# Attention stages of a two-layer transformer kernel: a stack ring of 8 units, a new order of work on five engines, and causal clearing moved to GpSimd

## The chip, the cores and the metric

The kernel runs on one core of a Trainium2 chip. The metric is the device time of one execution in microseconds (us). The core has TensorE (matmuls, in the profile PE, its weight loads PEld), VectorE (DVE), ScalarE (ACT), GpSimd (POOL) and SyncE (SP), whose queue issues most DMAs here.

## The reference

The input is 32 sequences of 256 tokens with 128 features. Two layers follow each other, each of an attention and a mixture of experts; every attention has 16 heads of width 8.

```
att = einsum('bhte,bhse->bhts', xw, x_h) / sqrt(d); att = softmax(att)      # layer 0: plain
o = einsum('bhts,bhsd->bhtd', att, vx) ...; o @ out_w.T + out_b
...
scores = einsum('bhqd,bhkd->bhqk', q, k) / sqrt(8)                          # inside layer 0's second part
scores = where(tril(ones), scores, -inf); attn = softmax(scores)            # causal
out = einsum('bhqk,bhkd->bhqd', attn, v) ... @ Wo.T
...
attn = softmax(einsum('bhnc,bhmc->bhnm', rms_norm(q), rms_norm(k)) * scale) # layer 1: plain
out = attn @ v ... @ Wproj + bproj
```

Between the attentions stand projections, layer statistics, a top-1 expert choice over 4 experts and one with capacity over 8. The change touches none of them.

## The kernel before, in words

The program is a chain of blocks with a barrier between them. Three of them are `attend`: "plain" (148 to 620 us of the span), "causal" (876 to 1376 us) and "plain" again (1852 to 2322 us).

`attend` works through 64 **units**. A unit is half a sequence's heads: 8 heads as `UP` = 4 pairs `p`; two units make a sequence, here called a **pair of steps**, an even step (`k` even) and an odd step. For each unit `u`:

- SP loads query and key stacks and values from memory by 5 DMAs (`load`, L703 and L706) into a ring of 4 units.
- First pass, `scores1` (TensorE, L759 plain, L757 causal): 4 matmuls for each p into one of two PSUM places `max_ring`. In the causal stage two more matmuls (L764) add a mask of -1e30. VectorE takes the negative row maxima (`maxima`, L934). GpSimd splits them in two bf16 parts (L1010, L1013), TensorE turns them (`turn_max`, L793), ScalarE copies them (`rows`, L1025), and SP carries them by 2 DMAs (`bring_max`, L714) into two more rows of the query stack.
- Second pass, `scores2` (L824, causal mask L829): keys by queries, with the maximum already subtracted, into one of two places `exp_ring`. ScalarE takes the exponential (`exps`, L1033).
- `values` (L841, 16 instructions in the trace) multiplies probabilities and values, with a column of ones for the sum; once for p = 0, 1 and once for p = 2, 3. ScalarE copies the result (`keep_values`, L1041).
- Once in a pair of steps: `turn_values` (L856) into `max_ring[0]`, `normalize` (L947, L952) on VectorE, `turn_heads` (L866), `keep_heads` (L1049), `output` (L876) and `add_output` (L961), `moments` (L95).

The engines run their own instruction streams in order, and semaphores tie them. In step `u` TensorE does second pass and values of unit u, the first pass of unit u+2 (VectorE its maxima), and `turn_max` of unit u+1. A group of `scores1` may start only when its place is free: `place_for_scores1` waits for the maxima that read it last (`s_read`), for `normalize` (`t_read`) or `add_output` (`added`). The second pass of unit u waits at p = 0 for the DMAs of `bring_max` (`mrow_in`). In SP's queue the load of unit u+3 stands ahead of `bring_max` of unit u+1, and waits for the values of unit u-1.

## Time and profile before

| | |
|---|---|
| median of 3 runs | 2623.66 us (2622.31 to 2623.76) |
| the profiled execution | 2623.76 us, its span 2622.0 us |
| TensorE busy over the span | 1958.3 us, 75% |
| VectorE | 1616.4 us, 62% |
| ScalarE | 1352.2 us, 52% |
| GpSimd | 593.8 us, 23% |
| mean granted TensorE clock | 0.857 of 2.4 GHz |

Busy shares are means over stages with different limits, so each stage is to be read by itself. A matmul's own duration holds its way through the array; how fast groups follow each other is read from their starts.

### The profile page before, as it was taken

How to read it: one execution, taken by the hardware profiler on the slowest of the kernel's cores; microseconds unless marked ns; L12 is line 12 of the kernel's file. 1: busy time of each engine (PE TensorE's matmuls, PEld its weight loads, DVE VectorE, ACT ScalarE, POOL GpSimd, SP SyncE). 2: the span in 40 equal slices, each digit the busy share in tenths (PEclk: the TensorE clock that was granted, in tenths of full speed). 3: DMA queues.
4: the chain of work that ended last, by engine and by line, in shares of the span. 5: the costliest groups of instructions: out<-in, count | busy, mean ns of one | idle time of the engine just before them, and what ended most of it. 6: DMA issues, size and time to landing. Idle time of an engine off the chain costs nothing. (4 is left out here: it accounts for less than half of the span.)

```text
span 2622.0 us, 58755 instructions
## 1 busy us (share of the span) xinstructions
PE 1958.3 (75%) x18220; PEld 1177.3 (45%) x18220; DVE 1616.4 (62%) x3058; ACT 1352.2 (52%) x2447; POOL 593.8 (23%) x975
## 2 busy tenths in 40 slices
PE   4747888885579799999985189466478788863697
PEld 3414434443457344444445178333234344443586
DVE  7547777776956466666654123499577777745132
ACT  3537777774323355555551034277477777741243
POOL 5510000001433100000004635233100000017344
PEclk8569999998955699999995589787699999975799
DMA  6842222231434322222211267366322222222342
GB/s 193 262 128 91 90 93 94 90 96 59 128 105 140 101 66 65 64 64 63 63 38 57 93 215 239 104 199 199 109 66 71 67 67 71 66 87 95 109 124 58
DMA packets 350422, 274.48 MB, mean 105 GB/s; under 512 B 86707, under 2 KB 299599, under 8 KB 350336
## 3 DMA queue, kind: packets, MB, share of 16 engines
q1 hardware_dynamic: 339008, 248.40, 31.6%
q0 software_dynamic: 11328, 25.04, 2.7%
q8 instruction: 41, 0.67, 0.1%
q14 instruction: 45, 0.37, 0.0%
HBM read 142.03 MB, written 132.47 MB: 105 GB/s over the span
## 5 line engine op out<-in xcount | busy, mean ns | idle before, releaser
L934 DVE TENSOR_REDUCE plain_neg<-plain_max 128x4 f32<-128x1024 f32 x512 | 609.1, 1221 | 164.3 <-PE plain_max L759 164.1
L1033 ACT ACTIVATE plain_prob<-plain_exp 128x1024 f32<-128x1024 f32 x512 | 515.5, 1022 | 211.8 <-PE plain_exp L824 210.9
L934 DVE TENSOR_REDUCE causal_neg<-causal_max 128x6 f32<-128x768 f32 x256 | 245.5, 959 | 129.4 <-PE causal_max L764 125.1
L841 PE MATMUL plain_exp<-plain_prob,plain_vst 128*9 128x256 f32 x4096 | 274.1, 386 | 41.1 <-ACT plain_prob L1033 41.0
L1033 ACT ACTIVATE causal_prob<-causal_exp 128x768 f32<-128x768 f32 x256 | 207.4, 811 | 187.8 <-PE causal_exp L829 187.8
L759 PE MATMUL plain_max<-kept_kst,kept_qst 48*128 48x256 bf16 x2048 | 206.2, 281 | 109.3 <-DMA plain_vst<-v_rows 66.2
L824 PE MATMUL plain_exp<-kept_qst,kept_kst 50*128 50x256 bf16 x2048 | 201.1, 274 | 58.4 <-DMA kept_qst<-plain_mrow 55.8
L1010 POOL TENSOR_TENSOR plain_msp<-plain_neg,plain_nil 128x16 bf16<-128x16 f32 x128 | 28.3, 221 | 839.4 <-DVE plain_neg L934 839.4
L759 PEld LDWEIGHTS plain_max<-kept_kst,kept_qst 48*128 48x128 bf16 x2048 | 66.8, 95 | 217.7 <-DMA plain_vst<-v_rows 69.1
L841 PEld LDWEIGHTS plain_exp<-plain_prob,plain_vst 128*9 128x9 f32 x4096 | 87.3, 90 | 157.7 <-ACT plain_prob L1033 75.4
L824 PEld LDWEIGHTS plain_exp<-kept_qst,kept_kst 50*128 50x128 bf16 x2048 | 85.1, 95 | 120.4 <-issue 95.0
L1409 DVE TENSOR_SCALAR e_hid<-e_h,e_wx 128x256 f32<-128x256 f32 x70 | 30.7, 479 | 152.6 <-PE e_h L1437 152.6
L1849 DVE TENSOR_SCALAR e_hid<-e_h,e_b 128x256 f32<-128x256 f32 x80 | 35.0, 479 | 140.4 <-PE e_h L1878 140.4
L1010 POOL TENSOR_TENSOR causal_msp<-causal_neg,causal_nil 128x16 bf16<-128x16 f32 x64 | 14.1, 221 | 444.3 <-DVE causal_neg L939 444.3
L841 PE MATMUL causal_exp<-causal_prob,causal_vst 128*9 128x256 f32 (+1 forms) x2048 | 107.9, 328 | 1.8 <-ACT causal_prob L1033 1.8
L1041 ACT ACTIVATE plain_usb<-plain_exp 128x256 f32<-128x256 f32 x256 | 95.0, 371 | 24.4 <-PE plain_exp L841 20.9
L764 PE MATMUL causal_max<-kept_mask_qk,kept_ident 128*128 128x256 bf16 x512 | 102.8, 283 | 0.0
L1747 POOL DMA_INDIRECT out<-e_res,e_tok x80 | 78.2, 978 | 103.6 <-DVE e_res L1835 90.8
L829 PE MATMUL causal_exp<-kept_mask_kq,kept_ident 128*128 128x256 bf16 x512 | 101.0, 279 | 0.0
L757 PE MATMUL causal_max<-kept_kst,kept_qst 48*128 48x128 bf16 (+1 forms) x1024 | 88.6, 252 | 15.6 <-DMA causal_vst<-v_rows 12.7
L1326 POOL DMA_INDIRECT joined<-e_res,e_tok x70 | 68.4, 978 | 94.7 <-DVE e_res L1399 83.4
L824 PE MATMUL causal_exp<-kept_qst,kept_kst 50*128 50x256 bf16 (+1 forms) x1024 | 87.2, 249 | 2.2 <-DMA kept_qst<-causal_mrow 2.1
(306 smaller groups left out, 3848.1 us busy)
## 6 DMA issues: line engine op xcount, KB each, us to landing
kept_qst<-qk_stacks SPq DMA_DIRECT2D x384, 96.0 KB, 2.3
kept_kst<-qk_stacks SPq DMA_DIRECT2D x384, 96.0 KB, 2.3
e_wx<-w_experts SPq DMA_DIRECT2D x35, 514.5 KB, 4.0
slots<-plain_empty SPq DMA_DIRECT2D x16, 645.0 KB
e_tok<-slots SPq DMA_DIRECT2D x40, 258.0 KB, 2.8
plain_vst<-v_rows SPq DMA_DIRECT2D x128, 72.0 KB, 2.4
e_tok<-places SPq DMA_DIRECT2D x35, 258.0 KB, 3.0
qk_stacks<-plain_parts SPq DMA_DIRECT2D x64, 128.0 KB, 2.0
```

The source lines that it names most:

```text
L757: nc.tensor.matmul(out, q, kst[rows, k, p, 0:(t + 1) * P], start=t == 0, stop=False)
L759: i = nc.tensor.matmul(place[:, x, t * T:(t + 1) * T], q, kst[rows, k, p, :], start=True, stop=True)
L764: i = nc.tensor.matmul(out, m.ident16[:, :], m.mask_qk[:, :, :], start=False, stop=True)
L824: i = nc.tensor.matmul(out, key, qst[rows, k, p, q0:T], start=kt == 0 or not causal, stop=not causal)
L829: i = nc.tensor.matmul(out, m.ident16[:, :], m.mask_kq[:, :, :], start=False, stop=True)
L841: i = nc.tensor.matmul(place[32 * g:32 * g + VW, q0:T], vst[:, k, kt, h, :], prob[:, h // 2, h % 2, T * kt:T * kt + T - q0], start=kt == 0 ...
L934: nc.vector.tensor_reduce(neg[:, k % 2, :, :, p].rearrange("p t x -> p x t"), scores, AX.X, ALU.max, negate=True).then_inc(s_read, 1)
L1010: nc.gpsimd.tensor_tensor(hi, n_, nil[:, :].rearrange("p (t q) -> p t q", t=TT * 2), ALU.add)\
L1033: nc.scalar.activation(prob[:, p, :, :], exp_ring[(0, 0, 1, 1)[p]][:, :, 0:SW], ACT.Exp, scale=SCALE)\
L1041: nc.scalar.activation(usb[:, 2 * (k % 2) + qd, :], exp_ring[qd][:, 0, 0:T], ACT.Copy).then_inc(u_out, 1)
L1326: nc.gpsimd.indirect_dma_start(out=m.joined, out_offset=bass.IndirectOffsetOnAxis(ap=tok[:, i % R, t, NUMBER:ROW].bitcast(u32), axis=0), i ...
L1747: nc.gpsimd.indirect_dma_start(out=out_rows, out_offset=bass.IndirectOffsetOnAxis(ap=tok[:, i % R, t, NUMBER:ROW].bitcast(u32), axis=0), i ...
```

## The change

In all three `attend` stages: the ring of stacks has 8 units in place of 4, and 5 units are loaded ahead; a load waits for the values of unit u-3, and `bring_max` stands ahead of the load in SP's queue. The loop body has 8 steps, and runs 6 times in place of 14. Odd steps use the places of `max_ring` as 1, 0, 1, 0 in place of 1, 0, 1, 1; `output` writes to `max_ring[1]`; `normalize` is one piece; `turn_heads` moves from the odd step to the even one. `turn_max` is given the tile position (0, 0) and another bank. On ScalarE `keep_values` of the unit before goes ahead of `rows`.

In the causal stage: the second pass has no mask. GpSimd instead writes zeros over the probabilities above the diagonal (`clear_later`, for each p one 1-element `tensor_tensor` and one `affine_select` over 128x512 f32), and `values` waits for this (`masked`) in place of the exponential. The first pass's mask is added by 4 matmuls that use 64 rows each, in place of 2 of 128 rows.

```diff
-    RING = 4
+    RING = 8
+    BATCHES = RING // 2
+    LEAD = 5
...
-        prob = sb("prob", [P, UP, 2, SW])
+        prob = sb("prob", [P, UP, 2, TT * T])
+        gate = sb("gate", [P, UP])
...
-            return (0, 1, 1, 0)[p] if k % 2 == 0 else (1, 0, 1, 1)[p]
+            return (0, 1, 1, 0)[p] if k % 2 == 0 else (1, 0, 1, 0)[p]
...
-                if has_unit(j, k, 3):
-                    if past(s):
-                        sp.wait_ge(pv_done, s * 2)
-                    load(j + (k + 3) // RING, (k + 3) % RING)
                 if has_unit(j, k, 1):
                     bring_max(j + (k + 1) // RING, (k + 1) % RING)
-                if clears and k == 3:
-                    clear_slots(j)
+                if has_unit(j, k, LEAD):
+                    if past(s - 2):
+                        sp.wait_ge(pv_done, s * 2 - 4)
+                    load(j + (k + LEAD) // RING, (k + LEAD) % RING)
+                if clears and k % 4 == 3:
+                    clear_slots(j * (RING // 4) + k // 4)
...
-                    for x in range(2):
-                        out = place[:, x, :].rearrange("p (t c) -> p t c", t=2)[:, :, 0:P]
-                        i = nc.tensor.matmul(out, m.ident16[:, :], m.mask_qk[:, :, :], start=False, stop=True)
+                    for part, c0 in enumerate((0, HALF)):
+                        for x in range(2):
+                            rows = slice(HALF * x, HALF * x + HALF)
+                            out = place[:, x, :].rearrange("p (t c) -> p t c", t=2)[:, :, c0:P]
+                            i = nc.tensor.matmul(out, m.pick[rows, part, :], m.mask_qk[rows, :, 0:P - c0],
+                                                 start=False, stop=part == 1)
                 i.then_inc(s_ready, 1)
...
 
-                s, u = j * RING + k, (j * RING + k) + 2
+                u = (j * RING + k) + 2
                 if k % 2 == 0:
-                    if p == 0 and has_output(*((j, k - 1) if k else (j - 1, RING - 1))):
-                        pe.wait_ge(added, j * 2 + k // 2 - 1)
-                    elif p == 0:
-                        if past(u * UP - 2):
-                            pe.wait_ge(s_read, u * UP - 2)
-                    elif p == 1:
-                        if past(u * UP):
-                            pe.wait_ge(s_read, u * UP)
-                    elif p == 2:
-                        pe.wait_ge(s_read, u * UP + 2)
-                    elif has_normalize(j, k):
-                        pe.wait_ge(t_read, j * 2 + k // 2)
-                    else:
-                        pe.wait_ge(s_read, u * UP + 1)
+                    if p == 1 and has_output(*((j, k - 1) if k else (j - 1, RING - 1))):
+                        pe.wait_ge(added, j * BATCHES + k // 2 - 1)
+                    elif p == 3 and has_normalize(j, k):
+                        pe.wait_ge(t_read, j * BATCHES + k // 2)
+                    elif past(u * UP + (0, -1, 2, 1)[p]):
+                        pe.wait_ge(s_read, u * UP + (0, -1, 2, 1)[p])
                 else:
-                    pe.wait_ge(s_read, u * UP + (-1, 0, 1, 3)[p])
+                    pe.wait_ge(s_read, u * UP + (-1, 0, 1, 2)[p])
...
                 for t in range(TT):
-                    i = nc.tensor.matmul(exp_ring[1][0:4 * UP, 0, T + t * P:T + (t + 1) * P],
+                    i = nc.tensor.matmul(exp_ring[1][0:4 * UP, 1, t * P:(t + 1) * P],
                                          msp[:, k % 2, t, :, :, :].rearrange("p x r q -> p (x r q)"),
-                                         m.ident16[:, :], start=True, stop=True)
+                                         m.ident16[:, :], start=True, stop=True, tile_position=(0, 0))
...
-                        i = nc.tensor.matmul(out, key, qst[rows, k, p, q0:T], start=kt == 0 or not causal,
-                                             stop=not causal)
-                if causal:
-                    for x in range(2):
-                        out = place[:, x, :].rearrange("p (t c) -> p t c", t=2)[:, :, 0:P]
-                        i = nc.tensor.matmul(out, m.ident16[:, :], m.mask_kq[:, :, :], start=False, stop=True)
+                        i = nc.tensor.matmul(out, key, qst[rows, k, p, q0:T], start=True, stop=True)
...
-                pe.wait_ge(exp_done, u * UP + 2 * qd + 2)
+                pe.wait_ge(masked if causal else exp_done, u * UP + 2 * qd + 2)
...
+                even = k % 2 == 0
                 next_scores(0)
                 if here:
                     scores2(j, k, 0)
@@ -904,22 +903,26 @@
                     if not behind:
                         pe.wait_ge(mrow_ready, 1)
                     turn_max(j + (k + 1) // RING, (k + 1) % RING)
-                if has_output(j, k):
-                    turn_heads(j, k)
                 next_scores(1)
                 if here:
                     scores2(j, k, 1)
                 if has_normalize(j, k):
                     turn_values(j, k)
-                next_scores(2)
+                if not even:
+                    next_scores(2)
                 if here:
                     scores2(j, k, 2)
+                next_scores(2 if even else 3)
+                if here:
                     values(j, k, 0)
+                if has_normalize(j, k):
+                    turn_heads(j, k)
+                if here:
+                    scores2(j, k, 3)
+                if even:
+                    next_scores(3)
                 if has_output(j, k):
                     output(j, k)
-                next_scores(3)
-                if here:
-                    scores2(j, k, 3)
             steps(pe, step)
...
-            def step(j, k):
-                if not has_unit(j, k, 0):
-                    return
+            def split(j, k):
...
+
+            def clear_later(j, k, p):
+                pool.wait_ge(exp_done, (j * RING + k) * UP + p + 1)
+                diagonal = prob[:, p, :, :].rearrange("p x (t c) -> p (x t) c", c=T)[:, :, 0:P]
+                nc.gpsimd.tensor_tensor(gate[:, p:p + 1], m.prior[:, 0:1], m.prior[:, 0:1], ALU.add)
+                nc.gpsimd.affine_select(out=diagonal, in_=diagonal, compare_op=ALU.is_ge, fill=0.0, base=0,
+                                        pattern=[[0, 2 * TT], [1, P]], channel_multiplier=-1).then_inc(masked, 1)
+
+            split(0, 0)
+
+            def step(j, k):
+                if has_unit(j, k, 1):
+                    split(j + (k + 1) // RING, (k + 1) % RING)
+                if causal and has_unit(j, k, 0):
+                    for p in range(UP):
+                        clear_later(j, k, p)
```

In the table of ScalarE's and VectorE's steps (diff not shown): VectorE does maxima 0, `moments`, maxima 1, `normalize`, maxima 2, 3 in an even step and maxima 0 to 3, `add_output` in an odd one; ScalarE does `exps` 0, `keep_values` of the unit before, `rows`, `exps` 1, `exps` 2, `keep_values`, in the even step `keep_heads`, and `exps` 3. The key stacks' first fill (L1983) covers 8 units; the small tiles `mask_qk` and `pick` are made once.

TensorE, fifth step of the first plain stage (an even one), from `turn_max` on, before (L759 first pass, L824 second pass, L856 `turn_values`, L841 `values`):

```order
L793 MATMUL plain1_exp1<-kept_ident16,plain1_msp 16x128 x2
L759 MATMUL plain1_max1<-kept_kst,kept_qst 128x256 x4
L824 MATMUL plain1_exp0<-kept_qst,kept_kst 128x256 x4
L856 MATMUL plain1_max0<-kept_ident,plain1_usb 128x128 x8
L759 MATMUL plain1_max1<-kept_kst,kept_qst 128x256 x4
L824 MATMUL plain1_exp1<-kept_qst,kept_kst 128x256 x4
L841 MATMUL plain1_exp0<-plain1_prob,plain1_vst 9x256 x8
L759 MATMUL plain1_max0<-kept_kst,kept_qst 128x256 x4
L824 MATMUL plain1_exp1<-kept_qst,kept_kst 128x256 x4
```

The same place of the changed kernel (L763 first pass, L823 second pass, L851 `turn_values`, L835 `values`, L861 `turn_heads`):

```order
L792 MATMUL plain1_exp1<-kept_ident16,plain1_msp 16x128 x2
L763 MATMUL plain1_max1<-kept_kst,kept_qst 128x256 x4
L823 MATMUL plain1_exp0<-kept_qst,kept_kst 128x256 x4
L851 MATMUL plain1_max0<-kept_ident,plain1_usb 128x128 x8
L823 MATMUL plain1_exp1<-kept_qst,kept_kst 128x256 x4
L763 MATMUL plain1_max1<-kept_kst,kept_qst 128x256 x4
L835 MATMUL plain1_exp0<-plain1_prob,plain1_vst 9x256 x8
L861 MATMUL plain1_exp0<-kept_ident,plain1_o 128x128 x2
L823 MATMUL plain1_exp1<-kept_qst,kept_kst 128x256 x4
L763 MATMUL plain1_max0<-kept_kst,kept_qst 128x256 x4
```

The second pass's third group has moved ahead of the first pass's third, `turn_heads` has come in behind `values`, and the first pass's last group, which waits for `normalize`, now closes the step.

SP's queue in a step of the first plain stage, before (L703 and L706 are `load`, L714 is `bring_max`):

```order
L703 DMA kept_qst<-qk_stacks 48x1024
L703 DMA kept_kst<-qk_stacks 48x1024
L703 DMA kept_qst<-qk_stacks 48x1024
L703 DMA kept_kst<-qk_stacks 48x1024
L706 DMA plain_vst<-v_rows 128x2x72
L714 DMA kept_qst<-plain_mrow 2x4x256 x2
```

The changed kernel (L718 is `bring_max`, L707 and L710 are `load`):

```order
L718 DMA kept_qst<-plain_mrow 2x4x256 x2
L707 DMA kept_qst<-qk_stacks 48x1024
L707 DMA kept_kst<-qk_stacks 48x1024
L707 DMA kept_qst<-qk_stacks 48x1024
L707 DMA kept_kst<-qk_stacks 48x1024
L710 DMA plain_vst<-v_rows 128x2x72
```

The two DMAs of `bring_max` now stand ahead of the five of the load.

GpSimd at a step of the causal stage in the changed kernel (before there are only the two rows of the split in a step):

```order
L1007 TENSOR_TENSOR causal_msp<-causal_neg,causal_nil 128x4x4
L1010 TENSOR_TENSOR causal_msp<-causal_neg,causal_msp 128x4x4
L1015 TENSOR_TENSOR causal_gate<-kept_prior 128x1
L1016 AFFINE_SELECT causal_prob<-causal_prob 128x4x128
L1015 TENSOR_TENSOR causal_gate<-kept_prior 128x1
L1016 AFFINE_SELECT causal_prob<-causal_prob 128x4x128
L1015 TENSOR_TENSOR causal_gate<-kept_prior 128x1
L1016 AFFINE_SELECT causal_prob<-causal_prob 128x4x128
L1015 TENSOR_TENSOR causal_gate<-kept_prior 128x1
L1016 AFFINE_SELECT causal_prob<-causal_prob 128x4x128
```

Four clears of unit u now stand between the split of unit u+1 and that of unit u+2.

## Rows read from the trace of the kernel before

**Rows 1.** Windows of two stages: us, busy (instructions), clock, DMA share, GB/s.

```profile
200.00:600.00 400.00, 323.05 (x4190) 161.78 (x4188) 312.53 (x372) 293.36 (x431) 25.27 (x114) 1.00 0.29 90
900.00:1350.00 450.00, 448.76 (x5430) 211.51 (x5422) 288.39 (x452) 266.82 (x458) 27.02 (x122) 1.00 0.22 64
```

**Rows 2.** `rows` (L1025) in the three stages: ns min/median/max, first and last start.

```profile
L1025 ACT ACTIVATE plain_mrow<-plain_exp x64: 357/373/374, 163.6 to 601.7; 16x256 bf16<-16x256 f32 x64
L1025 ACT ACTIVATE causal_mrow<-causal_exp x64: 357/373/374, 891.1 to 1354.0; 16x256 bf16<-16x256 f32 x64
L1025 ACT ACTIVATE plain_mrow<-plain_exp x64: 357/373/375, 1867.6 to 2307.2; 16x256 bf16<-16x256 f32 x64
```

**Rows 3.** Waits, 200 to 600 us: us in total, times, longest us.

```profile
PEld plain_max L759 <- DVE plain_o L952: 27.6, 29, 1.0
PE plain_exp L824 <- DMA kept_qst<-plain_mrow: 25.0, 53, 0.6
```

**Rows 4.** Timeline of the first plain stage: start us, us long, [idle before <-releaser].

```profile
401.09 0.20 PEld L866 LDWEIGHTS plain_exp<-kept_ident,plain_o 128*128 128x128 f32 x2
...
401.28 0.37 ACT L1025 ACTIVATE plain_mrow<-plain_exp 16x256 bf16<-16x256 f32 x1
...
401.46 0.39 PE L759 MATMUL plain_max<-kept_kst,kept_qst 48*128 48x256 bf16 x4
...
401.69 0.38 PE L824 MATMUL plain_exp<-kept_qst,kept_kst 50*128 50x256 bf16 x4
...
401.89 2.36 DVE L934 TENSOR_REDUCE plain_neg<-plain_max 128x4 f32<-128x1024 f32 x2 [0.94 <-PE plain_max L759]
...
402.12 1.94 ACT L1033 ACTIVATE plain_prob<-plain_exp 128x1024 f32<-128x1024 f32 x2
...
404.08 1.32 SPq L714 DMA_DIRECT2D kept_qst<-plain_mrow  x2
...
404.17 0.71 PE L876 MATMUL plain_max<-plain_wo,plain_oT 128*128 128x128 f32 x4
...
406.64 0.39 PE L824 MATMUL plain_exp<-kept_qst,kept_kst 50*128 50x256 bf16 x4 [0.50 <-DMA kept_qst<-plain_mrow]
...
406.96 1.05 PE L841 MATMUL plain_exp<-plain_prob,plain_vst 128*9 128x256 f32 x16
...
408.03 0.12 PEld L759 LDWEIGHTS plain_max<-kept_kst,kept_qst 48*128 48x128 bf16 x4
...
408.14 0.37 ACT L1025 ACTIVATE plain_mrow<-plain_exp 16x256 bf16<-16x256 f32 x1
...
408.91 1.09 PE L856 MATMUL plain_max<-kept_ident,plain_usb 128*128 128x128 f32 x8 [0.26 <-ACT plain_usb L1041]
...
409.93 0.11 PEld L759 LDWEIGHTS plain_max<-kept_kst,kept_qst 48*128 48x128 bf16 x4 [0.17 <-DVE plain_neg L934]
```

**Rows 5.** Timeline of the causal stage, same columns.

```profile
1108.60 0.34 PE L757 MATMUL causal_max<-kept_kst,kept_qst 48*128 48x128 bf16 x4
...
1108.87 0.39 PE L764 MATMUL causal_max<-kept_mask_qk,kept_ident 128*128 128x256 bf16 x2
...
1109.19 0.34 PE L824 MATMUL causal_exp<-kept_qst,kept_kst 50*128 50x256 bf16 x4
...
1109.47 0.39 PE L829 MATMUL causal_exp<-kept_mask_kq,kept_ident 128*128 128x256 bf16 x2
...
1109.79 0.84 PE L841 MATMUL causal_exp<-causal_prob,causal_vst 128*9 128x256 f32 x16
1109.98 0.81 ACT L1033 ACTIVATE causal_prob<-causal_exp 128x768 f32<-128x768 f32 x1 [0.47 <-PE causal_exp L829]
```

**Rows 6.** GpSimd groups by form: busy us, mean ns | idle us before.

```profile
L306 POOL TENSOR_TENSOR plain_parts<-plain_rest,plain_parts 128x512 bf16<-128x512 f32 x32 | 37.6, 1174 | 48.4 <-ACT plain_parts L592 48.4
...
L2005 POOL TENSOR_SCALAR_AFFINE_SELECT kept_mask_qk<-kept_mask_qk 128x256 bf16<-128x256 bf16 x1 | 0.4, 409 | 0.0
...
L2002 POOL TENSOR_SCALAR_AFFINE_SELECT kept_ident<-kept_ident 128x128 f32<-128x128 f32 x1 | 0.3, 294 | 0.2 <-POOL kept_prior L1983 0.2
```

More of the change, by code:

```diff
@@ L1058, in step @@
                     exps(j, k, 0)
+                if past(s) and has_unit(j, k, -1):
+                    keep_values(jj, kk, 1)
                 if has_unit(j, k, 1):
                     rows(j + (k + 1) // RING, (k + 1) % RING)
-                if past(s) and has_unit(j, k, -1):
-                    keep_values(jj, kk, 1)
-                if has_output(j, k):
-                    keep_heads(j, k)
                 if here:
@@ L1068, in step @@
                     keep_values(j, k, 0)
+                if has_normalize(j, k):
+                    keep_heads(j, k)
+                if here:
                     exps(j, k, 3)
```

124 lines of the change are left out of this document (69 added, 55 removed).

## The prediction, made before the run

> **What bounds the kernel now.** I read first, for each attention stage, how far apart its units run. `rows` (L1025) is executed once a unit, so its first and last start give the period: the first plain stage (601.7-163.6)/63 = 6.95 us, the causal one (1354.0-891.1)/63 = 7.35, the last plain one (2307.2-1867.6)/63 = 6.98 [rows 2]. A pair of steps therefore takes 13.91, 14.70 and 13.96 us, and there are 31.5 of them in each stage.
>
> Then the busy times of a stretch inside two stages [rows 1]. In the causal stage TensorE is busy for 448.76 of 450 us, at clock 1.00: it sets the pace. In the plain stage nobody does: TensorE 323, VectorE 312.5, ScalarE 293 of 400 us. VectorE's share makes 13.91 x 312.5/400 = 10.9 us in a pair. The three missing microseconds are waits in a circle, so I looked for waits of TensorE, whose stream all others hang on. Two stand out in the waits of this stretch [rows 3]. The group of the first pass behind `normalize` is held for 27.6 us in 29 pairs, 0.95 us a pair. The second pass waits 25.0 us in 53 units for the DMAs of the maxima, 0.47 us each, 0.94 a pair.
>
> The timeline says why the latter come late [rows 4]: `rows` ends at 401.28+0.37 = 401.65, but `bring_max` is issued only at 404.08, since five load DMAs stand ahead of it in SP's queue; the second pass starts at 406.64, 2.56 us after the issue. The circle second pass, values, `turn_max`, `rows`, DMA, second pass is then 406.64 less 401.28 for DMA and queue, and 408.14 less 406.64 for the rest: 5.36 + 1.50 = 6.86 us, which is the period of a unit. Here is the bound of the plain stages.
>
> **The change in the plain stages.** `bring_max` goes ahead of the load, which takes 404.08-401.65 = 2.4 us out of that circle: 4.4 us are left, no bound any more. The loads also no longer wait for values. Next: what is late then? I lay out one pair with lengths from the rows [rows 4]. Groups of four matmuls follow each other 0.23 us apart (401.46 to 401.69) and have their result 0.39 after the start. From a second-pass group to values 0.32 (406.64 to 406.96), values last 1.05, the next group comes 1.07 behind their start with `turn_max` between (408.03), about 1.0 without, and `rows` can start 1.18 behind (408.14). `turn_values` holds TensorE for 1.02 (408.91 to 409.93), for its own switch ahead of it I take 0.42, 0.1 more than for values; `turn_heads` 0.37 (401.09 to 401.46); `output` 0.71. Exponentials follow each other after 1.94-1.02 = 0.92, maxima after 2.36-1.22 = 1.14; the copies follow after about 0.28.
>
> Even step, time 0 at its first exponential. The exponential before ended at 0.10, so the values of unit u-1 start at 0.15, their copy at 1.26, `rows` at 1.54 (ends 1.91). First pass 1 at 1.22, second pass 1 at 1.45, exponential 1 at 1.87. `turn_values` 1.87 to 2.89, second pass 2 at 2.89, exponential 2 at 3.31, first pass 2 at 3.12, values 3.44, their copy 4.55, `turn_heads` 4.42, second pass 3 at 4.79, exponential 3 at 5.21, first pass 3 at 5.02. It ends at 6.13. DMAs of the maxima: 1.91+2.6 = 4.5, ahead of the next second pass at 5.48.
>
> Odd step. The same until exponential 1 at 1.87; second pass 2 at 1.96 and exponential 2 at 2.79, as no `turn_values` is between. First pass 3 needs the maxima of group 1, which run 1.64 to 2.87; it starts at 2.92, values at 3.24, second pass 3 at 4.24, exponential 3 at 4.66, `output` 4.56 to 5.27, the next even step's first two groups 5.27 and 5.50: next exponential at 5.92. VectorE has done its maxima by then: its 10.9 us fit in.
>
> The pair is 6.13+5.92 = 12.05 us. `normalize` now overlaps second pass 2 and values, so its 0.95 us are gone, as is the DMA wait's 0.94: 13.91-1.89 = 12.02, the same by another way. I take 12.05. Gain: 31.5 x (13.91-12.05) = 58.6 us in the first stage, 31.5 x (13.96-12.05) = 60.2 in the last, 119 together. Bounds: from below VectorE's 10.9 with a little wait, 11.4; from above only the larger of the two waits is won, 12.96.
>
> **The change in the causal stage.** Removed from TensorE per p: the second pass's mask, 0.32 us (1109.47 to 1109.79), and in the first pass two full 256-column matmuls, 0.32 (1108.87 to 1109.19), become two concurrent pairs of 256 and 128 columns without a change of row tiling. A score group is 0.27 with its switch (1108.60 to 1108.87), of which I take 0.11 as the switch; so first pass 0.16+0.16 and second pass 0.16, about 0.5 in place of 1.19 [rows 5]. 8 x 0.69 = 5.5 us a pair leave TensorE, which is the bound, so 14.70 could become 9.2. VectorE's 288.39 of 450 make 9.4 us and ScalarE's 266.82 make 8.7 [rows 1]. Neither gets it, because of what is added.
>
> Added: GpSimd clears every p before `values` may read it. No row shows a 512-element `affine_select`. It takes 294 ns for 128 elements and 409 for 256 [rows 6]; 115 ns more for 128 gives 294+3x115 = 0.64 us for 512. It can't be under the 0.41 us of 256 elements, and the nearest row above is the two-input operation on 512, 1.17 us; 0.64 is the extension of its own kind. An estimate of a one-element operation and the signals: 0.25. So 0.9 from the end of an exponential to the start of values. It stands twice in each unit on the path: exponential 3, clear, values, copy, `rows`; and exponential 1, clear, values, copy, exponential 3. In the order of the streams nothing covers it: `keep_values` stands ahead of the next exponential on ScalarE, and behind it wait `rows`, the maxima's DMAs and TensorE's next groups.
>
> Even step (exponential 0.81 long, following after 0.71; values 0.84, the next group 0.86 behind): clear until 0.95, values 1.1, copy 2.0, `rows` 2.28, first pass 1.96, second pass 1 at 2.30, exponential 1 at 2.70 (ends 3.51), `turn_values` 2.66 to 3.66, exponential 2 at 4.04; clear until 4.4, values 4.5, copy 5.4, `turn_heads` 5.3, second pass 3 at 5.67, exponential 3 at 6.07, the next step's at 6.9. Odd: values 1.0, exponential 1 at 2.6 (ends 3.4), clear, values 4.4, copy 5.3, second pass 3 at 5.26, exponential 3 at 5.64, `output` to 6.3, two groups, next at 7.0. Pair 13.9, gain 31.5 x 0.80 = 25 us. Each 0.1 us of a clear costs 4 x 0.1 x 31.5 = 12.6 us. With 0.53, midway to the lower bound, it is 39 us gained; with 1.17 it is 25-67 = 42 us lost.
>
> The Trainium skill, page "GPSIMD Engine Reference", section 3.1, gives about 1.8 cycles an element as the best case of a tight loop, 769 ns for 512 elements. By that the clear is 0.13 longer than by the slope of the rows here, and the total would come out 16 us later; the two rows here lie 0.9 ns an element apart, so I stay with them.
>
> At nothing: ten more load DMAs ahead of the first `bring_max` (about 0.5 us each) end before the first `rows`, at 163.6, 15 us into the stage [rows 2]; if that cover is gone, about 1 us in each stage. The longer first fill lies beside the input's loading. Eight loop steps instead of four make fewer loop ends.
>
> **Sum**, against the profiled execution's 2623.76 us, which is 0.1 over the median: 2623.8-119-25 = 2480 us.
>
> **Rivals.**
> - Only half of the plain gain: the in-order stream of TensorE makes another wait of the smaller one, pair 12.96. For it: the waits lie in one circle. Against: the layout finds no third wait of that size. 2623.8-60-25 = 2539.
> - The clears cost what a two-input operation costs, 1.17, or are stretched by VectorE's work. For it: GpSimd is on the path four times a pair. 2623.8-119+42 = 2547. The Trainium skill, "GPSIMD Engine Reference", section 8, says that GpSimd shares its SBUF interfaces with VectorE; the causal maxima read PSUM, and no row here shows the two together in this stage.
> - Better than laid out: plain pair 11.4, clear 0.53: 2623.8-160-39 = 2425.
> - Slower than before: the clear is so slow that it eats the plain gain too. That needs the causal pair at 14.70+119/31.5 = 18.5, thus 4.6 us more in four clears, 1.15 each: an `affine_select` of 1.8 us decides. At 2.1 us it gives 2623.8-119+158 = 2663. Against it: 0.9 ns an element in the rows.
>
> **Numbers.** Chances: the forecast 0.55, half gain 0.15, dear clears 0.12, better 0.12, slower 0.03, no change 0.03 (the new order wins nothing and the clears take the rest). The likeliest is 2480, its own range 2450 to 2515. The range of 8 in 10 reaches to the two rivals above and halfway to the one below: 2440 to 2545. Faster by over 0.2% (5 us, about what a measurement can tell) 0.94, within 0.02, slower 0.04.
>
> **What would show it.** In the profile after: `rows` every 6.0 us in the plain stages and every 6.95 in the causal one; `bring_max` issued within 0.1 us of the end of `rows`, and the second pass's wait for it gone; no 0.95 us wait for `normalize`; VectorE busy near 90% of the plain stages; in the causal stage TensorE down to some 70%, its values waiting for GpSimd, `affine_select` near 0.64 us. Wrong it goes if `affine_select` is over 0.9 us, if the plain stages show a new wait of TensorE of about 1 us a pair, or if the granted clock falls below 1.00 inside the causal stage, now that TensorE idles there.

## The result, and the profile after

The changed kernel takes 2427.34 us (median of 3 runs, 2425.17 to 2427.66) against 2623.66. The ratio is 0.9251 with a 95% interval of 0.923 to 0.9272: 196 us less, where 144 were forecast, and below the predicted range of 2440 to 2545. The two profiled spans lie 199.7 us apart, 2622.0 and 2422.3.

The rows of `rows` (now L1038) give the period of a unit, as in [rows 2]. One line for each stage, in their order: ns min/median/max, first and last start.

```profile
L1038 ACT ACTIVATE plain_mrow<-plain_exp x64: 356/356/373, 162.5 to 537.4; 16x256 bf16<-16x256 f32 x64
```
```profile
L1038 ACT ACTIVATE causal_mrow<-causal_exp x64: 356/356/372, 821.1 to 1223.6; 16x256 bf16<-16x256 f32 x64
```
```profile
L1038 ACT ACTIVATE plain_mrow<-plain_exp x64: 356/356/373, 1735.0 to 2110.2; 16x256 bf16<-16x256 f32 x64
```

A pair of steps takes (537.4-162.5)/31.5 = 11.90 us in the first plain stage, 12.78 in the causal one and 11.91 in the last; before it was 13.91, 14.70 and 13.96. The difference of the spans splits as follows: 63.2 us between the first and last of these rows in the first stage, 60.4 in the causal, 64.4 in the last, and 11.7 outside of them (the stages' first and last steps, and what lies between stages).

Windows inside two stages, to be read beside [rows 1]: us, busy (instructions) of PE, PEld, DVE, ACT, POOL, clock, DMA share, GB/s.

```profile
200.00:500.00 300.00, 271.71 (x3672) 140.04 (x3662) 272.21 (x327) 252.35 (x377) 22.09 (x101) 1.00 0.34 107
850.00:1200.00 350.00, 284.70 (x4872) 182.20 (x4871) 256.78 (x412) 232.51 (x412) 190.40 (x548) 1.00 0.26 75
```

In the plain stage VectorE is now busy for 91% (78% before). In the causal stage TensorE has fallen from over 99% to 81%, still at clock 1.00, GpSimd has risen from 6% to 54%, and no engine is full. The waits say who holds whom there. First those of the plain stage, 200 to 500 us (us in total, times, longest us):

```profile
PEld plain_max L763 <- DVE plain_neg L937: 24.8, 30, 0.9
PEld plain_exp L835 <- ACT plain_prob L1046: 23.6, 50, 0.7
DVE plain_neg L937 <- PE plain_max L763: 17.8, 50, 0.5
PE plain_max L763 <- DVE plain_neg L937: 16.2, 25, 0.7
```

Neither wait of [rows 3] is left among the long ones. In the causal stage, 850 to 1200 us:

```profile
POOL causal_gate L1015 <- ACT causal_prob L1046: 151.3, 137, 1.4
ACT causal_usb L1054 <- PE causal_exp L835: 87.4, 110, 1.1
PEld causal_exp L835 <- POOL causal_prob L1016: 79.5, 109, 1.2
...
PE causal_exp L835 <- POOL causal_prob L1016: 51.0, 82, 1.0
```

`values` waits for the clear twice a unit, as the prediction said that it would: its weight loads 79.5/109 = 0.73 us each, its matmuls 51.0/82 = 0.62.

The timeline of the plain stage shows the step that was moved in SP's queue (start us, us long), beside [rows 4]:

```profile
400.44 0.37 ACT L1038 ACTIVATE plain_mrow<-plain_exp 16x256 bf16<-16x256 f32 x1
...
400.84 1.31 SPq L718 DMA_DIRECT2D kept_qst<-plain_mrow  x2
...
402.43 0.33 SPq L707 DMA_DIRECT2D kept_qst<-qk_stacks  x1
...
404.62 0.39 PE L823 MATMUL plain_exp<-kept_qst,kept_kst 50*128 50x256 bf16 x4
...
404.94 1.05 PE L835 MATMUL plain_exp<-plain_prob,plain_vst 128*9 128x256 f32 x16
...
405.13 1.02 ACT L1046 ACTIVATE plain_prob<-plain_exp 128x1024 f32<-128x1024 f32 x1 [0.31 <-PE plain_exp L823]
```

`rows` ends at 400.81 and `bring_max` is issued at 400.84; before there were 2.4 us between the two. The next unit's second pass starts at 404.62, 3.8 us after the issue, without a wait of its own; ScalarE behind it waits for TensorE, not for a transfer.

### The profile page after: what moved, and what is told of

Read it like the earlier page. It is cut to its first block and busy times, and to the rows that moved or that the text cites. A ratio compares the mean times of both kernels' runs of the same rounds, so it can differ in the third digit from the quotient of the medians.

```text
span 2422.3 us, 58271 instructions
## 1 busy us (share of the span) xinstructions
PE 1782.1 (74%) x18220; PEld 1159.1 (48%) x18220; DVE 1604.6 (66%) x3058; ACT 1334.2 (55%) x2447; POOL 792.8 (33%) x1492
## 5 line engine op out<-in xcount | busy, mean ns | idle before, releaser
L1046 ACT ACTIVATE plain_prob<-plain_exp 128x1024 f32<-128x1024 f32 x512 | 509.9, 1022 | 49.4 <-PE plain_exp L823 43.1
L937 DVE TENSOR_REDUCE causal_neg<-causal_max 128x6 f32<-128x768 f32 x256 | 238.4, 953 | 85.8 <-PE causal_max L770 84.5
L835 PE MATMUL plain_exp<-plain_prob,plain_vst 128*9 128x256 f32 x4096 | 270.8, 382 | 31.2 <-ACT plain_prob L1046 31.0
L763 PE MATMUL plain_max<-kept_kst,kept_qst 48*128 48x256 bf16 x2048 | 192.9, 278 | 88.5 <-DVE plain_neg L937 50.5
L823 PE MATMUL plain_exp<-kept_qst,kept_kst 50*128 50x256 bf16 x2048 | 200.1, 273 | 3.7 <-DMA kept_qst<-plain_mrow 2.4
L1016 POOL TENSOR_SCALAR_AFFINE_SELECT causal_prob<-causal_prob 128x512 f32<-128x512 f32 x256 | 162.4, 634 | 0.0
L835 PE MATMUL causal_exp<-causal_prob,causal_vst 128*9 128x256 f32 (+1 forms) x2048 | 109.2, 331 | 65.7 <-POOL causal_prob L1016 61.6
L835 PEld LDWEIGHTS plain_exp<-plain_prob,plain_vst 128*9 128x9 f32 x4096 | 87.1, 90 | 145.2 <-ACT plain_prob L1046 64.8
L763 PEld LDWEIGHTS plain_max<-kept_kst,kept_qst 48*128 48x128 bf16 x2048 | 77.5, 95 | 146.5 <-DVE plain_neg L937 77.2
L823 PEld LDWEIGHTS plain_exp<-kept_qst,kept_kst 50*128 50x128 bf16 x2048 | 75.2, 95 | 76.1 <-ACT plain_prob L1046 30.3
L1015 POOL TENSOR_TENSOR causal_gate<-kept_prior 128x1 f32<-128x1 f32 x256 | 49.4, 193 | 181.2 <-ACT causal_prob L1046 180.3
L1054 ACT ACTIVATE causal_usb<-causal_exp 128x256 f32<-128x256 f32 x128 | 49.0, 383 | 105.6 <-PE causal_exp L835 105.6
L835 PEld LDWEIGHTS causal_exp<-causal_prob,causal_vst 128*9 128x9 f32 x2048 | 43.7, 90 | 123.2 <-POOL causal_prob L1016 95.1
```

The source lines that it names most:

```text
L763: i = nc.tensor.matmul(place[:, x, t * T:(t + 1) * T], q, kst[rows, k, p, :], start=True, stop=True)
L823: i = nc.tensor.matmul(out, key, qst[rows, k, p, q0:T], start=True, stop=True)
L835: i = nc.tensor.matmul(place[32 * g:32 * g + VW, q0:T], vst[:, k, kt, h, :], prob[:, h // 2, h % 2, T * kt:T * kt + T - q0], start=kt == 0 ...
L937: nc.vector.tensor_reduce(neg[:, k % 2, :, :, p].rearrange("p t x -> p x t"), scores, AX.X, ALU.max, negate=True).then_inc(s_read, 1)
L1016: nc.gpsimd.affine_select(out=diagonal, in_=diagonal, compare_op=ALU.is_ge, fill=0.0, base=0, pattern=[[0, 2 * TT], [1, P]], channel_multi ...
L1046: nc.scalar.activation(prob[:, p, :, 0:SW], exp_ring[(0, 0, 1, 1)[p]][:, :, 0:SW], ACT.Exp, scale=SCALE)\
```

## The experiments

All were timed on one chip at a time beside the kernel before (2619.59 to 2624.14 us there); ratios are to that kernel, with a 95% interval in brackets. "Pair" is the time of a pair of steps, worked out as above, for the three stages in order; a stage has 31.5 of them.

### Ring, queue and order apart

**The kernel before with the queue alone swapped** (ring of 4):

```diff
+                if has_unit(j, k, 1):
+                    bring_max(j + (k + 1) // RING, (k + 1) % RING)
                 if has_unit(j, k, 3):
...
                     load(j + (k + 3) // RING, (k + 3) % RING)
-                if has_unit(j, k, 1):
-                    bring_max(j + (k + 1) // RING, (k + 1) % RING)
```

> The kernel before (ring of 4 units), only with bring_max ahead of load in SP's queue. My theory: the circle of the maxima's DMAs opens, but a ring of 4 can't use it: the load of a unit is now issued after rows (about 1.4 us of bring_max, 2.5 us of five issues, 2.4 us to land), and the first pass, which needs it at the start of the next step, waits for it. The circle rows, bring_max, load, first pass, second pass, values, rows then makes about 8.3 us a unit: 16.6 us a plain pair, near 16.3 in the causal stage, some 2800 us in all, slower than before. Rival: the depth of the ring is not needed and the place in the queue alone gives the 0.94 us a pair: about 2565 us.

Measured: 2941.76 us, ratio 1.12 (1.1172 to 1.1229); pair 17.42, 18.08, 17.27. Waits of its first plain stage, 200 to 500 us:

```profile
PE plain_max L759 <- DMA plain_vst<-v_rows: 63.1, 31, 3.1
PEld plain_max L759 <- DMA plain_vst<-v_rows: 32.3, 16, 2.7
```

The first pass of unit u+2 now waits for its own load, which stands behind `bring_max` of unit u and so is issued only after the `rows` of unit u. The direction was expected, the size (318 us slower, where some 180 were expected) was larger. In part it is the clock: where TensorE idles behind such a wait (0.23 us busy of the 2.20 from 403.00 to 405.20), its granted clock falls soon after to 0.50, the lower of its two levels, from 407.00 to 411.00. Over 200 to 700 us it is 0.86, where it was 1.00 before over 200 to 600:

```profile
200.00:700.00 500.00, 364.59 (x4124) 186.41 (x4118) 312.03 (x368) 292.60 (x424) 24.71 (x112) 0.86 0.23 72
```

How much of the 318 us the clock makes was not taken apart. Moving `bring_max` ahead is thus no gain by itself: it needs a load that was issued long before.

**The kernel before with the ring of 8 and its queue, the old order:**

```diff
-    RING = 4
+    RING = 8
+    BATCHES = RING // 2
+    LEAD = 5
...
                 if has_unit(j, k, 1):
                     bring_max(j + (k + 1) // RING, (k + 1) % RING)
+                if has_unit(j, k, LEAD):
+                    if past(s - 2):
+                        sp.wait_ge(pv_done, s * 2 - 4)
+                    load(j + (k + LEAD) // RING, (k + LEAD) % RING)
```

> The kernel before with the ring of 8, five units loaded ahead and bring_max ahead of load, and nothing else: old order of the engines, old places, old masks. My theory: of the plain pair's 13.91 us the DMA wait of 0.94 us goes and the wait for normalize of 0.95 us stays: 13.0 us, 58 us less over both plain stages; the causal stage, where TensorE is full, keeps its 14.70: about 2566 us. Rival: the waits lie one behind the other and nothing is won without the new order: 2624 us.

Measured: 2575.14 us, ratio 0.9805 (0.9785 to 0.9825); pair 13.20, 14.70, 13.21. That is 9 us more than expected, with pairs of 13.2 for 13.0. The plain stages gain 0.36 us a unit, the causal one nothing: TensorE's work, not the circle, set its pace. In the plain stages the wait for `normalize` stays, at 0.95 us a pair as before (200 to 500 us):

```profile
PEld plain_max L761 <- DVE plain_o L954: 20.9, 22, 1.0
```

**The changed kernel with a ring of 4 and the old queue**, thus the order and the clears alone:

```diff
-    RING = 8
+    RING = 4
...
-    LEAD = 5
+    LEAD = 3
...
-                if has_unit(j, k, 1):
-                    bring_max(j + (k + 1) // RING, (k + 1) % RING)
                 if has_unit(j, k, LEAD):
-                    if past(s - 2):
-                        sp.wait_ge(pv_done, s * 2 - 4)
+                    if past(s):
+                        sp.wait_ge(pv_done, s * 2)
                     load(j + (k + LEAD) // RING, (k + LEAD) % RING)
+                if has_unit(j, k, 1):
+                    bring_max(j + (k + 1) // RING, (k + 1) % RING)
```

> The changed kernel with the ring of 4, three units ahead and load ahead of bring_max as before; the new order, places, masks and clears stay. My theory: the circle of rows, load, bring_max, second pass, values stays closed at about 7 us a unit, so the plain pair stays at 13.9 to 14.2 and the causal one comes to about 14 to 14.3: 2605 to 2640 us. Rival: the two parts simply add, the order alone brings half of the plain gain (12.96) and all of the causal one: about 2500 us.

Measured: 2591.3 us, ratio 0.9858 (0.9828 to 0.9887); pair 14.00, 13.60, 14.04. The expectation was missed by 14 us, in the causal stage: its pair is 13.60 where 14 to 14.3 was expected. The plain stages gain nothing at all from the order while the circle is closed. Waits of this kernel, 200 to 500 us:

```profile
PE plain_max L763 <- DMA plain_vst<-v_rows: 27.1, 42, 1.4
PE plain_exp L823 <- DMA kept_qst<-plain_mrow: 20.4, 42, 0.6
```

The ring alone gives 49 us and the order alone 33; together they give 196. Either one runs into the limit that the other takes away. The parts of the new order (places, one-piece `normalize`, `turn_heads`, `keep_values` ahead of `rows`) were not tried apart from each other.

**The changed kernel with the load ahead of `bring_max`**, its wait still on values of unit u-3:

```diff
-                if has_unit(j, k, 1):
-                    bring_max(j + (k + 1) // RING, (k + 1) % RING)
                 if has_unit(j, k, LEAD):
...
                     load(j + (k + LEAD) // RING, (k + LEAD) % RING)
+                if has_unit(j, k, 1):
+                    bring_max(j + (k + 1) // RING, (k + 1) % RING)
```

> The changed kernel with load ahead of bring_max in SP's queue, ring of 8 kept. My theory: since no load waits for a free place any more, the five load DMAs are issued while rows is not yet done, and bring_max comes no later than in the changed kernel: 2427 us within 5. Rival: it is the place in the queue that counts, bring_max is 2.4 us late again and the plain pair goes towards 13: about 2490 us.

Measured: 2427.92 us, ratio 0.9243 (0.9224 to 0.9262), and 11.91, 12.77, 11.90 a pair: the same as the changed kernel. The place in the queue is worth nothing, once the load in it doesn't wait.

**The same with the load's old, later wait** (values of unit u-1, ring still 8):

```diff
-                    if past(s - 2):
-                        sp.wait_ge(pv_done, s * 2 - 4)
+                    if past(s):
+                        sp.wait_ge(pv_done, s * 2)
```

> The load-first kernel (ring of 8, new order), in which each load again waits for the values of unit u-1 as before the change, though its place has long been free. My theory: neither the depth of the ring nor the place in the queue wins the 0.94 us by itself; it is this wait, ahead of bring_max, that closes the circle. The plain pair goes back to 14.0 and the causal one to 13.6, as with the order alone: 2585 to 2595 us. Rival: the depth of the ring counts, and the time stays near 2428 us.

Measured: 2566.27 us, ratio 0.9789 (0.9764 to 0.9814); pair 13.75, 13.44, 13.77. Waits, 200 to 500 us:

```profile
PE plain_exp L823 <- DMA kept_qst<-plain_mrow: 50.8, 42, 2.0
```

This one wait costs 138 us of the 196: values of u-1, five load DMAs, `bring_max` of u+1 and the second pass are a circle again. It is 20 us less dear than forecast, since with a ring of 8 the other wait of the ring of 4, that of the first pass for a load, does not come back.

### The causal stage

**Half the clear**: only the first key block is cleared; the second block's probabilities above the diagonal stay in, so this kernel leaves out part of the causal mask:

```diff
-                diagonal = prob[:, p, :, :].rearrange("p x (t c) -> p (x t) c", c=T)[:, :, 0:P]
+                diagonal = prob[:, p, :, 0:P]
...
-                                        pattern=[[0, 2 * TT], [1, P]], channel_multiplier=-1).then_inc(masked, 1)
+                                        pattern=[[0, 2], [1, P]], channel_multiplier=-1).then_inc(masked, 1)
```

> The changed kernel with affine_select over 256 elements in place of 512 (only the first key block is cleared; the second block's probabilities above the diagonal are left in, so the output is not the reference's). My theory: four clears of a pair lie on the path, each 0.22 us shorter (0.634 to 0.41): 0.9 us of the causal pair's 12.78, 28 us in all, about 2399 us. Rival: the clears are covered by other work and something else sets the causal pair: 2427 us.

Measured: 2394.42 us, ratio 0.913 (0.9115 to 0.9146); causal pair 11.92. GpSimd's rows by form (busy us, mean ns), first of the changed kernel, then of this one:

```profile
L1016 POOL TENSOR_SCALAR_AFFINE_SELECT causal_prob<-causal_prob 128x512 f32<-128x512 f32 x256 | 162.4, 634 | 0.0
...
L1015 POOL TENSOR_TENSOR causal_gate<-kept_prior 128x1 f32<-128x1 f32 x256 | 49.4, 193 | 181.2 <-ACT causal_prob L1046 180.3
```
```profile
L1016 POOL TENSOR_SCALAR_AFFINE_SELECT causal_prob<-causal_prob 128x256 f32<-128x256 f32 x256 | 104.0, 406 | 0.0
```

A clear 0.228 us shorter takes 12.78-11.92 = 0.86 us out of a pair; four clears in the circle would make 0.91. So GpSimd's part of the path stands in it four times a pair at nearly its full length.

**No clears, the old mask on TensorE** (full tile, two matmuls a p):

```diff
+                if causal:
+                    for x in range(2):
+                        out = place[:, x, :].rearrange("p (t c) -> p t c", t=2)[:, :, 0:P]
+                        i = nc.tensor.matmul(out, m.ident16[:, :], m.mask_kq[:, :, :], start=False, stop=True)
...
-                pe.wait_ge(masked if causal else exp_done, u * UP + 2 * qd + 2)
+                pe.wait_ge(exp_done, u * UP + 2 * qd + 2)
```

> The changed kernel without clears; the second pass's mask is added by TensorE again with two 128-row matmuls per p, as before. My theory: the wait for GpSimd (0.86 us, four times a pair) goes, but TensorE gets about 0.43 us for each p back, 3.4 us a pair, and is the bound again at 12.7 to 13.0: 2424 to 2434 us, the same as the changed kernel. Rival: TensorE has more room than this and the pair follows the shorter path to about 11: 2370 us; or the move to GpSimd is what won the causal stage and it goes back to 14.7: 2488 us.

Measured: 2430.03 us, ratio 0.927 (0.9254 to 0.9287); causal pair 13.00. Its window of 900 to 1200 us:

```profile
900.00:1200.00 300.00, 293.27 (x4458) 171.32 (x4452) 217.73 (x345) 200.66 (x344) 20.14 (x92) 1.00 0.24 73
```

TensorE is the bound again at 98%. Handing the mask to GpSimd brought 0.2 us a pair of the 1.92, or 7 us of the stage, and the intervals of the two kernels overlap: one limit for another nearly as high. The other 1.7 come from the rest of the change: the order and the first pass's smaller mask, over the ring, which by itself gave this stage nothing. Order and smaller mask were not tried apart.

**The mask on TensorE in the 64-row form of the first pass:**

```diff
+                if causal:
+                    for part in range(2):
+                        for x in range(2):
+                            rows = slice(HALF * x, HALF * x + HALF)
+                            width = HALF * (part + 1)
+                            out = place[:, x, :].rearrange("p (t c) -> p t c", t=2)[:, :, 0:width]
+                            i = nc.tensor.matmul(out, m.pick[rows, part, :], m.mask_kq[rows, :, P - width:P],
+                                                 start=False, stop=part == 1)
```

> The changed kernel without clears; the second pass's mask is added by four 64-row matmuls per p, as in the new first pass. My theory: 0.17 us of TensorE for each p, 1.4 us a pair, against 0.86 us of waiting in four places: the causal pair comes to 10.8 to 11.4 us, bound by TensorE's 10.7; about 2377 us, faster than the changed kernel. Rival: what sets the causal pair is VectorE's order and not the clears: about 2427 us.

Measured: 2432.0 us, ratio 0.9273 (0.9256 to 0.9289); causal pair 13.03. The expectation missed by 55 us. Part of the miss is plain: between loop turns a pair takes 12.09 us, not the 10.8 to 11.4 of the expectation. The rest comes in bursts. The rows of `rows` around one of them (start us, us long):

```profile
917.99 0.37 ACT L1044 ACTIVATE causal_mrow<-causal_exp 16x256 bf16<-16x256 f32 x1 [0.37 <-PE causal_exp L792]
928.41 0.36 ACT L1044 ACTIVATE causal_mrow<-causal_exp 16x256 bf16<-16x256 f32 x1
936.76 0.38 ACT L1044 ACTIVATE causal_mrow<-causal_exp 16x256 bf16<-16x256 f32 x1 [0.45 <-PE causal_exp L792]
942.38 0.36 ACT L1044 ACTIVATE causal_mrow<-causal_exp 16x256 bf16<-16x256 f32 x1
```

Two units of 10.4 and 8.3 us, then 5.6 again. At each of the five places where the loop jumps back the first unit takes 10.1 to 10.7 us in place of 5.7 and the second 6.7 to 8.8 in place of 6.4, 32 us in all. TensorE waits there for nothing that a semaphore shows, and the instruction queue moves ten times what it does in the changed kernel. Behind the stall the granted clock is at 0.50, the lower level, and TensorE's groups start 0.32 us apart in place of 0.17: a part of the 32 us is this clock. Two rows of TensorE, behind the stall and at the lower clock, and the window of the second:

```profile
924.48 0.34 PE L761 MATMUL causal_max<-kept_kst,kept_qst 48*128 48x128 bf16 x4 [2.68 <-issue]
...
928.64 0.53 PE L823 MATMUL causal_exp<-kept_qst,kept_kst 50*128 50x256 bf16 x4
```
```profile
926.00:930.00 4.00, 3.21 (x33) 1.76 (x27) 1.42 (x4) 1.36 (x4) 0.00 (x0) 0.50 0.00 0
```

Waits, then the DMA queue, both 900 to 1200 us; the last fence is the changed kernel's same row:

```profile
PEld causal_max L761 <- issue: 16.4, 10, 3.2
PE causal_max L761 <- issue: 13.4, 5, 3.0
```
```profile
q8 instruction: 49, 0.80, 1.1%
```
```profile
q8 instruction: 5, 0.08, 0.1%
```

**The same written out**, the causal loop as straight code:

```diff
-            with eng.Fori(1, UNITS // RING - 1) as j:
-                for k in range(RING):
-                    step(j, k)
+            if causal:
+                for j in range(1, UNITS // RING - 1):
+                    for k in range(RING):
+                        step(j, k)
```

> The tiled mask once more, with the causal stage's loop written out in full (64 steps, no branch); same work. In the tiled mask the steady pair was 12.09 us but five units at the ends of the eight-step loop body took 4 to 5 us more and their followers 2 to 3 us, with TensorE idle for nothing the profile shows and 49 instruction packets in 300 us against 5. My theory: TensorE's loop body no longer stays on the chip and is fetched again at each turn of the loop; written out, nothing is to be fetched twice on a jump, and the causal pair is 12.1 throughout: about 2402 us. Rival: it is the amount of TensorE code, and straight code stalls at least as much: 2432 us or more.

Measured: 2400.98 us, ratio 0.9152 (0.914 to 0.9165); causal pair 12.06, with no bursts. It fetches nearly as many instructions: its instruction queue and its window, 900 to 1200 us.

```profile
q8 instruction: 41, 0.67, 0.9%
```
```profile
900.00:1200.00 300.00, 288.00 (x5218) 194.65 (x5213) 230.31 (x372) 219.41 (x374) 21.60 (x98) 1.00 0.27 78
```

The looped kernel's window, the same columns:

```profile
900.00:1200.00 300.00, 271.48 (x4656) 180.02 (x4660) 206.98 (x334) 191.93 (x332) 19.40 (x88) 0.95 0.25 73
```

So neither the amount of code nor its transfer costs the 31 us by itself; the jump back must come to it. The looped kernel's packets come all along the body, 3, 2, 2 and 2 of them in four stretches of some 14.6 us from 913.5 us on, and not in a burst at the jump. That straight code is fetched ahead and a jump's target is not fits this, but it is my reading and not shown. How long a body may be is bounded by these kernels. The changed kernel has (4180+4172) matmuls and weight loads of TensorE in 300 us, or 178 in each of 46.9 units and about 1,420 in a body of eight; with the full mask, or with the half mask of the next experiment, 16 more a unit, about 1,550, and neither shows bursts; with this mask, 32 more, about 1,680, and it does. Other instructions of the body were not counted.

**Half and half**: p = 1 and 3 masked on TensorE as above, p = 0 and 2 cleared on GpSimd, in the loop:

```diff
-                if causal:
+                if causal and p % 2 == 1:
...
                 pe.wait_ge(exp_done, u * UP + 2 * qd + 2)
+                if causal:
+                    pe.wait_ge(masked, u * 2 + qd + 1)
...
+                if causal and has_unit(j, k, 0):
+                    for p in (0, 2):
+                        clear_later(j, k, p)
```

> As the tiled mask, but only for p = 1 and 3, whose exponentials values waits for; GpSimd clears p = 0 and 2, where there is time. My theory: the path is that of the tiled mask and TensorE has 0.7 us less: causal pair 10.6 to 11.2, 2368 to 2385 us, within 8 us of the tiled mask. Rival: GpSimd's clears of p = 0 and 2 end too late or delay its split of the maxima: 2400 us or more.

Measured: 2389.44 us, ratio 0.9117 (0.9101 to 0.9134); causal pair 11.75. This is 4 us above the expected range, and the tiled mask, which was to be within 8 us, is 43 us slower in its loop and 12 us slower written out. `values` is called after p = 1 and after p = 3, so the clears of p = 0 and 2 end beside the exponential that follows, and half of the mask's work fits on TensorE (279 us of 300 in the window of 900 to 1200). This beats both kernels, by 38 us against the changed one. Against the full mask on TensorE it wins 41 us, but there two things differ, the half on GpSimd and the 64-row form; against the whole mask in the 64-row form, written out, it wins 12.

**That kernel with all loops written out:**

```diff
-            with eng.Fori(1, UNITS // RING - 1) as j:
-                for k in range(RING):
-                    step(j, k)
...
+                for j in range(1, UNITS // RING - 1):
+                    for k in range(RING):
+                        step(j, k)
```

> The split mask with the loops of all three attend stages written out. In the plain stages the steps at the loop's ends take 6.38 and 6.17 in place of 5.77 and 6.06 us. My theory: with no loop the pair is 11.83 in place of 11.90, 2 us less in each plain stage, nothing in the causal one: 2384 to 2387 us. Rival: straight code must be fetched without end and stalls: 2395 us or more.

Measured: 2383.46 us, ratio 0.9092 (0.9079 to 0.9104), the fastest of the study; pair 11.81, 11.70, 11.80.

**The changed kernel written out likewise** (the same edit of the loop):

> The changed kernel with the loops of all three attend stages written out: the same two theories as for the split mask, from another start. Loop ends cost 4 to 5 us in all: 2422 to 2424 us. Rival: 2433 us or more.

Measured: 2421.69 us, ratio 0.9231 (0.9218 to 0.9243); pair 11.81, 12.71, 11.81. The interval meets that of the changed kernel, but all three stages show the gain, 0.09, 0.07 and 0.10 us a pair, or 8 us. The median gains 6, as it did for the half-and-half kernel. Part is given back outside of the stages' pairs: from the last `rows` of the first stage to the first of the causal one it is 286.5 us here and 283.8 in the changed kernel. So 6 to 8 us is what the ends of the loops cost.

## Why the prediction was wrong, step by step

- **What bounded the plain stages: right, though its sum proves nothing.** 5.36 and 1.50 us are the two parts of one stretch from `rows` to `rows`, and add up to the period of a unit whatever bounds it; that the circle holds the kernel is shown by the runs. The circle through SP's queue was the bound. With the wait back in the queue the pair is at 13.75, with ring and queue alone at 13.20 (12.96 was laid out as the case in which only one of the two waits is won), and with the order alone at 14.00.
- **The plain pair of 12.05: right, 0.15 too long.** It is 11.90 and 11.91, so 63.2+64.4 = 127.6 us where 119 were counted. `normalize`'s and the DMAs' waits are gone and VectorE is at 91%. The 0.15 is the error of the causal pair, below, in small. The even step was laid out with values 0.15 us after its exponential 0; in the odd step beside it TensorE is free for them 0.10 before it, and the timeline above has them at 404.94, 0.19 before the exponential at 405.13. The even step takes 5.96 us in place of 6.13.
- **The same 12.05 by another way, from two waits: luck.** The 0.95 us for `normalize` is the idle time of the weight loads, which overlap matmuls; the matmuls of the same groups idled less than half as long, and there was a third wait, of the first pass for its load, that was not counted. Both stood in the kernel before (200 to 600 us):

```profile
PE plain_max L759 <- DVE plain_o L952: 13.1, 29, 0.5
PE plain_max L759 <- DMA plain_vst<-v_rows: 12.2, 35, 1.4
```

- **The clear: right.** 634 ns where 0.64 us was the extension of [rows 6], and 0.91 us from the end of an exponential to the start of values where 0.9 was counted. The Trainium skill, page "GPSIMD Engine Reference", section 3.1, gives 769 ns for 512 elements as a best case; by that the total would have been 16 us later, and the trace does not agree.
- **The causal pair of 13.9: wrong. This is the step that failed**, and it carries 35 of the 56 us by which the gain between the spans (199.7 against 144) was undercounted. The even step was laid out as if exponential 3 of the step before ended 0.1 us after its start at time 0, so that the clear reached to 0.95 and values began at 1.1. The odd step, laid out next to it, started exponential 3 at 5.64 and the next exponential 0 at 7.0. Being 0.81 long, exponential 3 ended at 6.45, that is 0.55 us before the next one and not 0.1 after its start: the next values could begin 0.35 after it. I never put the one against the other. The causal timeline of the changed kernel shows it:

```profile
1003.41 0.81 ACT L1046 ACTIVATE causal_prob<-causal_exp 128x768 f32<-128x768 f32 x1
...
1004.44 0.63 POOL L1016 TENSOR_SCALAR_AFFINE_SELECT causal_prob<-causal_prob 128x512 f32<-128x512 f32 x1
...
1004.71 0.81 ACT L1046 ACTIVATE causal_prob<-causal_exp 128x768 f32<-128x768 f32 x1 [0.49 <-PE causal_exp L823]
...
1005.13 0.84 PE L835 MATMUL causal_exp<-causal_prob,causal_vst 128*9 128x256 f32 x16 [0.55 <-POOL causal_prob L1016]
...
1006.32 0.36 ACT L1038 ACTIVATE causal_mrow<-causal_exp 16x256 bf16<-16x256 f32 x1
```

  Exponential 3 ends at 1004.22, exponential 0 starts at 1004.71, and values at 1005.13, which is 0.42 after it and not 1.1: 0.68 us of the 1.12 by which the pair was too long. The even step takes 6.16 us in place of 6.9. The other 0.4 us are small parts of the odd step, 6.6 in place of 7.0: values 0.81 us after its exponential 0 in place of 1.0, exponential 3 2.90 after exponential 1 in place of 3.04, and 1.30 in place of 1.36 before the next step. The prediction's price of a clear, 12.6 us for each 0.1, was right (half the clear gave 0.86 x 31.5 = 27 us of the stage for 0.228, or 11.9 for each 0.1), so the clear's length and the four times that it stands on the path were right; the error is in when the first of the four starts, 0.68 us too late in every pair.
- **TensorE's share in the causal stage: too low.** Some 70% was forecast and 81% measured, though the pair is shorter: 0.81 x 12.78 = 10.4 us a pair, where 9.2 was counted. Putting the second pass's mask back (98% of 13.00, 12.7 us) costs TensorE 2.3 us a pair or 0.29 a p, where 0.43 was counted as saved. It did not set the pace here, so the sum did not feel it, but it is the room that the whole mask in 64-row form lacked: 96% of 12.06 us.
- **The stages' ends at nothing: too little.** The spans give 11.7 us outside the 63 intervals between `rows`. Half of them, 5.6 us, lie between the last `rows` of the first stage and the first of the causal one: 289.3 us before, 287.8 with ring and queue alone, 286.0 with the order alone, 283.8 with both. So ring and order both have a part; for the rest it was not tried.
- **The rivals.** The case "better than laid out" gave 2425, near what came, but by a plain pair of 11.4 and a clear of 0.53, and neither is what the trace shows: that it comes near is luck. The one in which clears cost a two-input operation's time is out by the 634 ns. The one with half of the plain gain, 60 us, is nearest to the ring and queue alone, which brought 46 us in the two plain stages.
- **The clock** stayed at 1.00 in the causal stage, though TensorE idles for 19% of it.

## What to carry to other kernels

Where a pair of steps is laid out by hand, close it to a ring: take the end of the last step as the start of the first, and go round again until the period repeats. A wait that stands in a DMA queue is a wait for everything behind it (138 us here), and once it is long over, the place in the queue no longer matters (0.6 us). Before a whole job is moved to an idle engine, try to move only the half that this engine can finish beside other work: that was worth 38 us here over moving all of it, and 12 over moving none, with the mask in the same 64-row form and written out.

## What the hardware showed besides

- With a loop body of about 1,680 matmuls and weight loads, the instruction queue moved 49 packets in 300 us, and the two units behind a jump back took 10.4 and 8.3 us in place of 5.7 and 6.4; with about 1,550 it moved 5 and 9 packets, and no unit was late. The granted clock fell to 0.50 behind the stall, to 0.95 as the mean of the window, and the same code without the jump kept 1.00.
- In the kernel before with the queue alone swapped, TensorE idled for 2.02 us until 405.26; from 407 to 411 us its granted clock was 0.50, and a group of the first pass took 0.61 to 0.63 us there in place of 0.39.
- Ends of loops that fit cost less, but not nothing: written out, the half-and-half kernel is at 2383.46 us against 2389.44.
- GpSimd's `affine_select` on f32 took 294, 406 and 634 ns for 128, 256 and 512 elements, 0.9 ns an element, and a 1-element `tensor_tensor` 193 ns.
